# Flamingo block on one core: side work of the attention periods put at other half steps

## The edit

Nothing is computed differently; the table puts work at other half steps. In periods 2 to 4 the other sample's rows are normalised at half steps 6 and 8 (13 and 14 before), transposed at 9 (15) and its queries made at 10 and 12 (16 and 18), so that it now comes ahead of the main sample's normalisation. The next values move from 10 and 12 to 14 and 15, the experts from 17 to 18, and what follows them by one. In period 5 the same normalisation and transposes go from 3 to 6 to half steps 6 to 9. In period 0 five loads go to later half steps, and in period 1 a key split goes from 16 and 18 to 10 and 12.

```diff
-    put(0, 3, ("LNC", (2, 0, NT)), ("LD", ("w2",)))
-    put(0, 4, ("SPLIT", ("Q", 1, 1)), ("LD", ("k1",)))
-    put(0, 5, ("LNN", (0, 2, 0, 2)))
+    put(0, 3, ("LNC", (2, 0, NT)))
+    put(0, 4, ("SPLIT", ("Q", 1, 1)))
+    put(0, 5, ("LNN", (0, 2, 0, 2)), ("LD", ("w2",)))
...
-    put(0, 8, ("VV", (1, 0)), ("LD", ("moe0",)))
+    put(0, 8, ("VV", (1, 0)))
...
-    put(0, 12, ("LNN", (0, 3, 2, 4)), ("LD", ("moe1",)))
+    put(0, 12, ("LNN", (0, 3, 2, 4)))
+    put(0, 13, ("LD", ("k1",)))
...
-    put(0, 18, ("LD", ("o",)))
+    put(0, 16, ("LD", ("moe0",)))
+    put(0, 21, ("LD", ("moe1",)))
+    put(0, 24, ("LD", ("o",)))
...
-    pair(1, 16, "SPLIT", "K", 3, step=2)
+    pair(1, 10, "SPLIT", "K", 3, step=2)
...
             if l == 0:
-                pair(p, 10, "VV", p + 1, step=2)
+                pair(p, 14, "VV", p + 1)
...
+        if two:
+            put(p, 6, ("LNN", (0, p - 2, 0, 2)))
+            put(p, 8, ("LNN", (0, p - 2, 2, 4)))
+            pair(p, 9, "XT", step=0)
+            pair(p, 10, "SPLIT", "Q", B + p - 2, step=2)
         if 2 <= p <= B + 1:
-            st(p, 1, p - 2, NT - 1)
-            put(p, 1, ("LNC", (p - 2, 0, NT)))
+            st(p, 2, p - 2, NT - 1)
+            put(p, 2, ("LNC", (p - 2, 0, NT)))
             put(p, 20, ("BIAS", (p - 2, 1)))
         if p == B + 1:
-            put(p, 3, ("LNN", (0, p - 2, 0, 2)))
-            put(p, 4, ("LNN", (0, p - 2, 2, 4)))
-            pair(p, 5, "XT")
+            put(p, 6, ("LNN", (0, p - 2, 0, 2)))
+            put(p, 8, ("LNN", (0, p - 2, 2, 4)))
+            pair(p, 9, "XT", step=0)
             pair(p, 10, "SPLIT", "Q", B + p - 2, step=4)
...
-        put(p, 10, ("LNP", (int(two), b, 0, NT)))
+        put(p, 10, ("LNP", (0, b, 0, NT)))
...
-            if two:
-                put(p, 13, ("LNN", (1, p - 2, 0, 2)))
-                put(p, 14, ("LNN", (1, p - 2, 2, 4)))
-                pair(p, 15, "XT", step=0)
-                pair(p, 16, "SPLIT", "Q", B + p - 2, step=2)
...
-                put(p, 17 + k, ("ME", (b, k // (NE // 2), k % (NE // 2))))
+                put(p, 18 + k, ("ME", (b, k // (NE // 2), k % (NE // 2))))
             for t in range(NT - 1):
-                st(p, 21 + 4 * t, b, t)
+                st(p, 22 + 4 * t, b, t)
```

## The program it belongs to

```python
# shapes: x, ctx_1024 (4, 512, 256)
x = x + tanh(g_xattn[0]) * attention0(layernorm(x), ctx_1024)
x = x + tanh(g_ffn[0]) * experts(layernorm(x))
x = x + tanh(g_xattn[1]) * attention1(layernorm(x), ctx_1024)
x = x + tanh(g_ffn[1]) * bitlinear2(gelu(bitlinear1(layernorm(x))))
# attention: softmax((q Wq + bq)(k Wk + bk) / 4) (v Wv + bv), then Wo, bo
# experts: softmax of 8 router logits, the 2 largest, weighted sum of x @ expert
# bitlinear: rows scaled to 127 and rounded, ternary weights
```

## Where the time went without the edit

| | before |
|---|---|
| median of 3 runs | 717.14 us |
| profiled execution, its own time | 719.21 us |
| its span | 717.4 us |
| mean granted TensorE clock | 0.986 |
| TensorE (PE) busy | 677.0 us, 94% |
| VectorE (DVE) busy | 546.0 us, 76% |
| ScalarE (ACT) busy | 418.1 us, 58% |
| GpSimd (POOL) busy | 162.8 us, 23% |
| chain that ended last | PE 79%, ACT 8%, DVE 5%, DMA 3%, issue 3% |

### Profiler output for the unedited kernel

One profiled execution on the slowest core, in us unless ns is written; L12 is line 12 of the kernel. 1 busy time (PEld: TensorE's weight loads), 2 busy tenths in 40 slices (PEclk: granted clock), 3 DMA queues, 4 the chain that ended last, 5 costly groups with the idle time before them and its releaser, 6 DMA issues.

```text
span 717.4 us, 10185 instructions
## 1 busy us (share of the span) xinstructions
PE 677.0 (94%) x3628; PEld 337.8 (47%) x3628; DVE 546.0 (76%) x1201; ACT 418.1 (58%) x538; POOL 162.8 (23%) x244
## 2 busy tenths in 40 slices
PE   4898999999999999999999999989999999999878
PEld 2433433454555555554554555544444444444345
DVE  3687887788888688886788887867498849996274
ACT  2246676855345744557345573375876677767755
POOL 6115244541001220122201221023130221021032
PEclk9999999999999999999999999989999999999989
DMA  7968669424120242302502053131722060300001
GB/s 237 253 162 311 191 212 293 108 46 134 45 74 2 46 133 44 75 2 81 126 17 75 9 130 85 33 89 44 177 60 61 1 177 24 82 2 18 1 15 45
DMA packets 39026, 66.74 MB, mean 93 GB/s; under 512 B 5184, under 2 KB 13888, under 8 KB 38720
## 3 DMA queue, kind: packets, MB, share of 16 engines
q1 hardware_dynamic: 38128, 65.57, 32.9%
q10 hardware_dynamic: 848, 0.53, 0.3%
HBM read 38.29 MB, written 27.26 MB: 91 GB/s over the span
## 4 chain that ended last, share of the span: by engine, by line
PE 79%; ACT 8%; DVE 5%; DMA 3%; issue 3%; SPq 1%; POOL 1%; ACTq 0%; DVEq 0%
PE psO L860 15%; PE psS L822 14%; PE psX L773 8%; PE psT L846 8%; PE psX L923 6%; PE psX L899 4%; PE psX L924 4%; PE psX L925 4%; PE psX L793 3%; ACT pt L1106 3%; PE psX L978 2%; DVE mx L1320 2%; PE psX L879 2%; PE psX L970 2%; DMA qs<-mt 1%
## 5 line engine op out<-in xcount | busy, mean ns | idle before, releaser
L1106 ACT ACTIVATE pt<-psT 128x1024 f32<-128x1024 f32 x250 | 255.6, 1022 | 203.6 <-PE psT L846 201.7
L1320 DVE TENSOR_REDUCE mx<-psS 128x1 f32<-128x512 f32 x512 | 325.3, 681 | 50.8 <-PE psS L822 50.7
L822 PE MATMUL psS<-ks,qs 48*128 48x512 f32 x512 | 142.6, 499 | 2.3 <-DVE mx L1320 2.1
L860 PE MATMUL psO<-pt,vg 128*32 128x512 f32 x1024 | 137.7, 610 | 0.3 <-ACT pt L1106 0.3
L846 PE MATMUL psT<-qs,ks 50*128 50x512 f32 x500 | 111.0, 412 | 4.5 <-DMA qs<-mt 2.5
L822 PEld LDWEIGHTS psS<-ks,qs 48*128 48x128 f32 x512 | 56.6, 184 | 120.9 <-issue 63.3
L1467 DVE SCALAR_TENSOR_TENSOR xs<-psX,coef,xs 128x256 f32<-128x256 f32 x128 | 61.8, 483 | 28.4 <-PE psX L925 24.7
L623 POOL TENSOR_TENSOR parts<-qf,parts 128x512 fp32r<-128x512 f32 x30 | 38.4, 1280 | 110.0 <-ACT parts L1050 110.0
L642 POOL TENSOR_SCALAR lnw<-mv 128x4 f32<-128x4 f32 x14 | 3.2, 227 | 261.5 <-DVE mv L1210 261.5
L846 PEld LDWEIGHTS psT<-qs,ks 50*128 50x128 f32 x500 | 50.3, 186 | 17.3 <-ACT pt L1106 9.3
L923 PE MATMUL psX<-moeh,xh 128*128 128x512 f32 x128 | 58.0, 454 | 0.0
(11 more groups left out here) (143 smaller groups left out, 780.1 us busy)
## 6 DMA issues: line engine op xcount, KB each, us to landing
ks<-kd SPq DMA_DIRECT2D x64, 192.0 KB, 3.8
qs<-qd SPq DMA_DIRECT2D x64, 192.0 KB, 4.7
kd<-parts SPq DMA_DIRECT2D x16, 512.0 KB, 3.0
qd<-parts SPq DMA_DIRECT2D x16, 512.0 KB, 2.7
kd<-parts SPq DMA_DIRECT2D x16, 256.0 KB, 3.5
qd<-parts SPq DMA_DIRECT2D x16, 256.0 KB, 3.4
ctxb<-in_ctxT SPq DMA_DIRECT2D x7, 512.0 KB, 5.1
xs<-in_x SPq DMA_DIRECT2D x4, 512.0 KB, 6.4
```

The source lines that it names most:

```text
L822: mm(psS[:, i % 3, :], qs[at:at + KR, 2 * g + a, k * P:(k + 1) * P], ks[at:at + KR, 2 * g + a, :], start=True, stop=True).then_inc(pe_s, 1)
L860: i = mm(psO[32 * j:32 * j + 32, :], vg[:, p % 2, k, g * GH + j, :], pt[:, s % RING, j, :], start=k == 0, stop=k == NT - 1, tile_position= ...
L1106: a(pt[:, G % RING, 2 * half:2 * half + 2, :], t_home(n("T")), ACT.Exp, scale=SCALE).then_inc(a_exp, 1)
L1320: v.tensor_reduce(mx[:, w // GH % 2, r, col:col + 1], psS[:, i % 3, :], AX.X, ALU.max).then_inc(v_max, 1)
```

## On the chip

The kernel now needs 1.5% more time.

The changed kernel takes 728.92 us (median of 4 runs, 725.13 to 732.12) against 717.63 us before: ratio 1.0146, 95% interval 1.0088 to 1.0205. It is 1.5% slower, where 710 us, 1% faster, was forecast. The slower of its four runs are those with the lower mean granted clock: 0.991, 0.986, 0.984 and 0.977 go with 725.13, 728.0, 729.85 and 732.12 us.

What follows compares the result with a forecast made beforehand. The prediction took TensorE to bound the kernel, busy 677 of 717 us. It summed 717.1 - 2.3 (loads) - 2.5 (router clock) - 4 (period 5) + 2 (half step 12) = 710.3, said 710 us, range 705.5 to 715.

Steps and rivals of the forecast that it cites:

- TensorE bounds the kernel where the change acts: Whole kernel: TensorE is busy 677 of 717 us, no matmul goes away; only idle and lower-clock time can be won.
- The clock no longer falls around the router, 2.5 us won: Periods 2 and 3: other sample's transposes leave the router stretch, dense value matmuls enter; 2.5 of 3.3 us won.
- The loads moved away from the row maxima, 2.3 us won: First period: transposed scores wait twice for row maxima, 2.5 us together; loads in half steps without maxima win 2.3 us.
- Period 5, with the normalisation later, 4 us won: Period 5: sample 3's normalisation leaves half steps 3 and 4, sparing idle time and lower clock; 4 of 5.1 us won.
- Two evictions ahead of the maxima's transpose at half step 12, 2 us lost: Half step 12: maxima's transpose waits for two ScalarE evictions, perhaps 0.5 us more in each of four periods; 2 us lost.
- The way to the other side that was named: Periods 2 to 5: GpSimd's subtraction delays half step 12's transposes, clock falls, about 3 us each; 721 us; slower: chance 0.08.

## Review

### Why the prediction was wrong

The main cause: the change left half steps 16 and 17 of periods 1 to 4 without matmul side work. There VectorE, with the score maxima, the eviction of the values and the router, sets the pace. TensorE waits 1.4 us in each of the four periods (5.6 us), and behind the wait its clock falls to the lower level (8.4 us lost in periods 1 to 3 of the profile). With the second half of the values moved to half step 16 and nothing else, the waits shrink to 0.3 us, the clock stays at 1.00 in these periods, and the ratio to the kernel before goes from 1.0146 to 0.9944. With six matmuls there whose results nobody reads, the ratio is 1.0035: filling the hole with useless work alone takes 7.0 us off periods 1 to 4. With the experts back at half step 17 and 16 left bare, the waits stay, the falls get shorter, and the ratio is 1.0048.

Over the whole execution the mean granted clock is 0.986 before and after. What the clock loses more around the router it loses less at the opening of period 5 (3.3 us) and at the end of the kernel (3.5 us before, 1.65 us after). So the 8.8 us by which the profiled span grew show as 7.9 us more of idle time on TensorE, 6.7 of them in periods 1 to 4.

- **"TensorE bounds the kernel where the change acts."** This is the step that failed. It holds for the busy share (677 of 717 us), not for a bare half step. In the changed kernel's period 2, TensorE passes half steps 16 and 17 in 4.04 us (252.88 to 256.92), of which it waits 1.40: 2.64 us of its own work. VectorE has about 5.1 us for the same two, 2 x 1.28 us of maxima and 1.0 and 1.5 us of the router. The prediction counted what arrives at half steps 14 and 15 and never what is left at 16 and 17.
- **The clock no longer falls around the router, 2.5 us won.** The opposite came: 8.4 us lost to the clock around the router in periods 1 to 3 after, against 1.65 us in each of periods 2 and 3 before. The reason given, dense value matmuls beside the router, did not keep the clock up by itself; in these runs it stayed up where half step 16 was filled too: with the values at 14 and 16 the falls are gone. Even then periods 2 and 3 take 86.00 and 85.98 us against 86.01 and 86.21 before. The clock gave back about 1.7 us in each, but TensorE's idle time there rose by about 1 us (0.97 and 1.09 us before, 2.06 us in both with the values at 16).
- **The loads moved away from the row maxima, 2.3 us won.** This term was mis-sized: 0.7 us came. The two waits for the row maxima did vanish, yet the first output projection of period 1 starts only 0.72 us earlier. A new wait took their place: half of the experts' load, now issued at 90.13 us, shares the queue with query parts whose write takes 8.71 us to land (the median of these writes is 2.9 us), ScalarE can't reuse the buffer until 103.13 us, and the transposed scores wait 2.30 us behind it. From 44 to 137 us such waits of the transposed scores for ScalarE come to 3.4 us, against 1.1 us before. That the load causes this is read from the order of issue (the write at 94.34 us, the DMA engines busy throughout from 93 to 104 us), and no run isolated it. The Trainium skill says that within one queue of a DMA engine descriptors, the pieces of a transfer, start in order but are pipelined ("DMA: Bandwidth & Descriptors", section "Two DMAs through the same engine are not ordered"). The trace fits that: the load, issued first, landed 6.9 us after its issue, near 97 us, and the write near 103 us.
- **Period 5, with the normalisation later, 4 us won.** This came nearly as forecast. Before, its opening had a 1.82 us wait and 10 us at a clock of 0.67 (3.3 us); after, 26 us there have 0.75 us of idle time at 1.00. That is 5.1 - 0.75, about 4.4 us won.
- **Two evictions ahead of the maxima's transpose at half step 12, 2 us lost.** The size is near, but not for this reason. That transpose waits 0.43 to 0.45 us behind ScalarE's split in periods 2 to 4 and not at all in period 1 (1.3 us in total), against 0.35 us behind the values in each of four periods before (1.4 us): nothing was lost there. What came in addition at half step 12 is 1.5 us in four periods, in which the transposes wait for the rows that GpSimd normalises; that is the mechanism of the next point, so the near match is luck.
- **The way to the other side that was named**, GpSimd's subtraction delaying the main sample's normalisation so that the clock falls at half step 12, happened in its first half only. In period 2 the subtraction (1.29 us from 237.43 us) stands ahead of the rows on GpSimd, and the transposes wait 0.30 us for them. Such waits are at most 0.6 us, and the clock is 1.00 from 224 to 244 us, so there is no loss of 3 us a period. The slower outcome came from half steps that the forecast took as free.

Summed for the profiled executions: -0.7 (loads) + 5.6 (waits) + 8.4 - 3.3 (clock at the router) - 4.4 (period 5) + 1.4 (half step 12) = +7.0 of the measured 8.8 us. With the 1.9 us that the clock lost less at the end of the kernel, which nothing in the change explains, some 3.7 us are left over, in gaps that weren't sorted out.

### What to carry to other kernels

When side work leaves a step of a software pipeline, add up every engine's work in the step that stays behind, not only in the one it goes to: an engine with 76% of the span busy can be the bound of a step that the 94% engine has just been relieved of. A wait of 1.4 us can cost more than twice its length where the clock falls behind it: with the fall, 3.1 us in period 1 and 4.8 us in each of periods 2 and 3 here. If a piece has to move, leave something dense in its place; here one half of the values was enough.

### What was unexpected of the hardware

In one execution a wait of 1.4 us in an otherwise dense stretch was followed by a fall of the clock in three of four like periods (in period 2, 5 us at 0.50, 259 to 264 us), and by none in the fourth. A longer wait need not do it: with the key split of period 1 moved back to half steps 16 and 18, TensorE waited 2.16 us at half step 12 and the clock stayed at 1.00. Before the change the clock also fell with no wait at all (6.00 of 6 us busy at 0.72, between 243 and 249 us, with transposes and eight-column matmuls ahead of it). What decides between these cases stays open. About 1.3 us of matmuls whose results nobody reads, in the place of the wait, kept the clock up in all four periods.
